# A graph network with routed experts on one core: closing drains, maxima over partitions, look-ups, opening order and edge count

## The chip, the core and the metric

The kernel runs on one core of one Trainium2 chip, as one program. The metric is the device time of one execution in microseconds, as the median of several runs. The engines are named as in the profile: PE (TensorE matmul), PEld (TensorE weight load), DVE (VectorE), ACT (ScalarE), POOL (GpSimd) and SP (SyncE, which here issues DMAs only). A "q" behind a name is that engine's sequencer. POOL also issues the indirect DMAs, that is, the gathers and scatters by row index.

## The reference, cut to what matters

There are 3125 nodes with 256 features each, and 50000 edges sorted by `dst`. Four blocks follow each other, each added to `x` after a layer norm of `x`:

```python
# 1 two graph convolutions
h = segment_sum((h @ W)[src] * edge_weight[:, None], dst)          # twice
# 2 top-1 routing to 8 experts with a capacity, experts D -> F -> D
y = expert[idx](x) * prob * kept
# 3 two attention layers over the same edges plus self-loops, 4 heads and then 1 head
e = leaky_relu(es[src] + ed[dst]); w = exp(e - max_over_dst(e))
out = segment_sum(h[src] * (w / den[dst]), dst)
# 4 scores from one more attention layer, over 32768 other edges, 4 heads of 4 numbers
agg = segment_sum(h[src] * alpha, dst) + b_gat
scores = layernorm(agg).reshape(M, 4, 4).mean(1)                   # heads averaged
top2 -> softmax -> out = sum_e g[e] * (gelu(x @ W1[e] + b1[e]) @ W2[e] + b2[e])   # 4 experts, dense
```

## The kernel before, in words

The nodes lie in 25 tiles of 128 partitions. The program is a row of stages. Each stage is a `Phase` (its buffers and semaphores) with one `Block` in it: each engine has its own list of instructions, the order is the written order, and engines wait for each other by semaphores. A `Block` ends with a drain on each engine and a barrier. Behind that the `Phase` clears its semaphores from GpSimd (line 82), with a drain of its own ahead of the clearing, and all engines meet in a second barrier (line 83). In order of time the stages are c0 and c1 (function `convolve`), p1 between them (`project`), rt (routing), ex (experts), p2, t2 (attention, 4 heads), p3, t3 (attention, 1 head), gatep, and la (`last_stage`).

**The four edge passes (c0, c1, t2, t3).** The edges are cut into 56 blocks of 7 groups of 128. `gather_rows` lets GpSimd issue 392 indirect DMAs, one for each group, into a ring of seven blocks:

```python
for b in range(NBLK):
    if b >= DEPTH:
        pool.wait_ge(s_free, b - DEPTH + 1)
    for j in range(B):
        # indirect DMA of 128 rows of the table into G[:, b % DEPTH, j, :]
```

DVE builds a 128x128 one-hot matrix for each group (`place`, lines 1033 and 1036), PE multiplies it with the gathered rows (line 1076), and DVE adds the result to the tile of the destination (`add`, line 1043). c0 has two things besides: `Opening` normalises x (moments on DVE, square root and scaling on ACT, five turns of five tiles), stores the scaled rows as the table `support` from which the gathers read, and makes the index tables; `CountEdges` counts the 32768 edges of the last stage for each destination tile. Both run ahead of the first `place` on DVE and ahead of the first pass matmul on PE. The counted edges are put into order by 256 indirect writes (line 975), spread over rt, ex, p2 and p3 by the cuts `PUTS = (16, 206, 220)`.

**The maxima over partitions.** The attention layers take exp against a bound: the maximum of `es` over all nodes. With 4 heads, `SelfLoops` finds it by a transpose on TensorE, a reduction on DVE and a small matmul with ones. With 1 head (t3) and in the last stage GpSimd does it by `partition_all_reduce` (lines 1117 and 2061).

**The last stage.** The dense experts are 20 items (5 turns of tiles by 4 experts). Each is two calls of `first_layer` (line 2332; 8 matmuls a call, which the trace records as 16), ACT's gelu, then two calls of `second_layer` (line 2370; 8 and 12 matmuls, recorded as 16 and 24). Beside it 20 blocks of 14 groups of edges run: GpSimd gathers rows (line 2069), PE looks up the destination's term (`find`, line 2344: three words loaded from memory into PE's registers, then 14 matmuls whose tile numbers are register values), DVE weighs (lines 2148 to 2181), PE sums (`sums`, line 2357), and DVE adds the sums to `gacc` by tile (`collect`, line 2194). A call number k runs from 0 to 83; block b's `sums` stands behind call `due(b)` and its `find` four calls earlier. Behind the last block DVE computes norm, scores and gates (lines 2231 to 2273) with a square root and an exp from ACT, and then mixes the items into x (line 2286), 100 times for 25 tiles by 4 experts.

Of the kernel before, what the change touches and what calls it, by code (L numbers as in the profile page):

```python
# [5 lines left out]
P = 128  # L6
D = 256
# [12 lines left out]
DEPTH = 7  # L20
SLACK = 4
# [12 lines left out]
PUTS = (16, 206, 220)  # L34
# [113 lines left out]
def project(nc, m, name, kind, w, cols, heads=0, table=None, first=None, gat=0, bias=None, scales=(), puts=None, on_act=0, order=None, fetch=None):  # L148
# [18 lines left out]
    with Phase(nc, name) as f:  # L167
# [46 lines left out]
        with nc.Block() as block:  # L214
# [265 lines left out]
def gather_rows(pool, m, G, table, s_rows, s_free, loops=None):  # L480

    for b in range(NBLK):
        if b == 1 and loops is not None:
            loops.gpsimd(pool)
        if b >= DEPTH:
            pool.wait_ge(s_free, b - DEPTH + 1)
        for j in range(B):
            pool.indirect_dma_start(  # L488
                out=G[:, b % DEPTH, j, :], out_offset=None, in_=table[:, :],
                in_offset=bass.IndirectOffsetOnAxis(ap=m.src[:, b, j:j + 1], axis=0),  # L490
            ).then_inc(s_rows[b % DEPTH], 16)


class Opening:
# [3 lines left out]
    def __init__(self, nc, f, m, A, S, hot, table):  # L498
        self.m, self.A, self.table = m, A, table
# [41 lines left out]
        self.s_wt = f.sem("p_wt")  # L541
        self.s_wc = f.sem("p_wc")
# [3 lines left out]
    def sync(self, sp, m):  # L546
# [32 lines left out]
    def scalar(self, act, m):  # L579
        for i in range(TURNS):  # L580
# [22 lines left out]
    def vector(self, v, m):  # L603
# [3 lines left out]
        v.memset(raw[:, 0, :], 0).then_inc(self.s_fill, 1)  # L607
        v.memset(raw[:, 1, :], NP_ - 1).then_inc(self.s_fill, 1)
        v.memset(rawf[:, 2, :], 0.0).then_inc(self.s_fill, 1)
# [5 lines left out]
        v.wait_ge(self.s_edge, 6 * 16)  # L615
        step(v.tensor_copy(rawf[:, 0:2, :], raw))
        v.wait_ge(self.s_iota, 2)
        step(v.tensor_scalar(m.ident[:], m.iota[:, 0:P], m.pcol[:, 0:1], None, ALU.is_equal))
        v.sem_inc(self.s_row, 1)
# [27 lines left out]
        moments(0)  # L647
        column(0)
        scaled(0)
        for i in range(1, TURNS):  # L650
            moments(i)
            if i < 3:
                column(i)
            scaled(i)

# [57 lines left out]
        v.wait_ge(self.s_tab, 16 * TURNS)  # L713
# [122 lines left out]
class CountEdges:  # L836
# [21 lines left out]
    def load(self, eng, m):  # L858
        for k in range(2):
            eng.dma_start(self.raw[:, k, :], self.A["L1_ffn_edge_index"][k].rearrange("(p c) -> p c", p=P)).then_inc(self.s_edge, 16)  # L860

# [118 lines left out]
def convolve(nc, m, name, table, extra, into, fresh):  # L980


    with Phase(nc, name) as f:
# [3 lines left out]
        s_zero = f.sem("zero")  # L987
# [8 lines left out]
        with nc.Block() as block:  # L996
# [21 lines left out]
            def _(v):  # L1018
                for x in beside:
                    x.vector(v, m)  # L1020
                if fresh:
                    v.memset(into[:], 0.0).then_inc(s_zero, 1)
                    v.wait_ge(s_zero, 1)

# [26 lines left out]
                with v.Fori(1, turns) as i:  # L1051
                    t, b = visit_turn(nc, v, m, i)
                    place(2 * i, 0, t[1], b[0])
                    add(2 * i - 1, 1, t[0])
                    place(2 * i + 1, 1, t[2], b[1])
                    add(2 * i, 0, t[1])
# [4 lines left out]
            def _(pe):  # L1061
                for x in beside:
# [5 lines left out]
                with pe.Fori(0, turns) as i:  # L1068
                    t, b = visit_turn(nc, pe, m, i)
                    for p in range(2):  # L1070
                        n = 2 * i + p
                        pe.wait_ge(s_ready, b[p] + 1)
                        pe.wait_ge(s_S, n + 1)

                        for j in range(B):
                            ins = pe.matmul(m.ps[:, p, 0:D], S[:, p, j, :], G[:, ds(b[p] % DEPTH, 1), j, :],  # L1076
                                            start=(j == 0), stop=(j == B - 1))
                        ins.then_inc(s_mm, 1)


class SelfLoops:
# [4 lines left out]
    def __init__(self, f, m, hc, H, loops, at):  # L1086
# [8 lines left out]
        self.s_tops = f.sem("ltops")  # L1095
# [8 lines left out]
    def tensor(self, pe, m):  # L1104
        if self.H == 1:
            return
# [5 lines left out]

    def gpsimd(self, pool):
        if self.H > 1:
            return
        pool.wait_ge(self.s_top, 1)
        pool.partition_all_reduce(self.tops[:], self.top[:], P, bass.bass_isa.ReduceOp.max).then_inc(self.s_tops, 1)
# [5 lines left out]
    def vector(self, v, m):  # L1123
# [8 lines left out]
        if H > 1:  # L1132
            v.wait_ge(self.s_turn, 1)
            step(v.tensor_reduce(self.flat[:], m.ps[0:H, 6, 0:P], X_, ALU.max))
            step(v.tensor_scalar(self.diag[:], m.ident[0:H, 0:H], self.flat[:, 0:1], None, ALU.mult))
            v.sem_inc(self.s_diag, 1)
            v.wait_ge(self.s_wide, 1)
            step(v.tensor_copy(self.tops[:], m.ps[:, 7, 0:H]))
        else:
            v.wait_ge(self.s_tops, 1)  # L1140
# [28 lines left out]
def attend(nc, m, name, H, table, late):  # L1169
# [11 lines left out]
    with Phase(nc, name) as f:  # L1181
# [32 lines left out]
        with nc.Block() as block:  # L1214
# [9 lines left out]
            def _(pool):  # L1224
                gather_rows(pool, m, G, table, s_rows, s_free, loops)
# [1244 lines left out]
```

## Time and profile before

| | |
|---|---|
| median of three runs | 3060.26 us (3052.61 to 3063.36) |
| the profiled execution | 3059.35 us, its span 3057.5 us |
| mean granted TensorE clock | 0.853 |
| PE busy | 2136.9 us (70%) |
| POOL busy | 2087.6 us (68%) |
| DVE busy | 1665.3 us (54%) |
| ACT busy | 569.1 us (19%) |

The shares are means over stages that differ: in the edge passes POOL issues one gather after the other, in the last stage PE is nearly always at work. Times in the rows below count from the start of the span. In a group of rows "idle before" is what the engine waited just ahead of such an instruction, and behind the arrow stands what ended it; "issue" is a wait for nothing that the profile shows.

### The profile page before, as it was taken

What the parts mean: (1) busy time and instruction counts of PE and PEld (TensorE: products, weight loads), DVE (VectorE), ACT (ScalarE), POOL (GpSimd) and SP (SyncE); (2) the same over time, 40 slices, a digit from 0 to 9 for tenths busy, and PEclk for the clock granted to TensorE, in tenths of its full rate; (3) what the DMA queues carried; (4) which work ended last, traced back from release to release, by engine and by line L of the source; (5) the groups of instructions that cost most, each with busy time, mean ns of one, the idle gap of its engine ahead of it and who ended that gap; (6) DMA issues with size and microseconds to landing.
All of it is one profiled execution on the core that took longest, in us unless ns stands there. A gap on an engine that the chain in (4) does not pass through costs nothing. (4 is left out here: it accounts for less than half of the span.)

```text
span 3057.5 us, 43699 instructions
## 1 busy us (share of the span) xinstructions
PE 2136.9 (70%) x9289; PEld 1651.9 (54%) x9290; DVE 1665.3 (54%) x5805; ACT 569.1 (19%) x1998; POOL 2087.6 (68%) x2168
## 2 busy tenths in 40 slices
PE   2576666476666659994567767546666777999996
PEld 1465555365554546663355555435555556777774
DVE  6653334754343443214666667656655656466667
ACT  2000000200000032122455555430000004221121
POOL 4777777377777757776777777567777771777750
PEclk9998888788888859996798888778988886899998
DMA  5333333433333332324544445234545543222213
GB/s 154 102 104 104 105 104 105 149 113 104 105 105 105 105 128 83 107 65 83 137 130 131 132 129 132 75 90 129 132 129 131 132 128 97 66 54 58 43 14 111
DMA packets 175239, 321.76 MB, mean 105 GB/s; under 512 B 47748, under 2 KB 116930, under 8 KB 174762
## 3 DMA queue, kind: packets, MB, share of 16 engines
q0 software_dynamic: 94816, 217.12, 27.3%
q1 hardware_dynamic: 75396, 95.27, 9.9%
q10 hardware_dynamic: 4934, 8.35, 0.8%
q8 instruction: 31, 0.51, 0.1%
q14 instruction: 62, 0.51, 0.1%
HBM read 286.59 MB, written 34.00 MB: 105 GB/s over the span
## 5 line engine op out<-in xcount | busy, mean ns | idle before, releaser
L488 POOL DMA_INDIRECT c_G<-support,src_t x784 | 751.5, 959 | 305.6 <-issue 238.1
L488 POOL DMA_INDIRECT t_G<-atable,src_t x784 | 755.5, 964 | 256.4 <-issue 238.2
L1076 PE MATMUL ps<-c_G,c_S 128*128 x2240 | 621.5, 443 | 338.4 <-SPq L470 210.2
L1076 PEld LDWEIGHTS ps<-c_G,c_S 128*128 128x128 f32 x2240 | 495.0, 225 | 464.6 <-issue 380.2
L1402 PE MATMUL ps<-t_G,t_S 128*128 x1120 | 316.3, 442 | 70.6 <-DVE t_S L1323 70.5
L1402 PE MATMUL ps<-t_M,t_S 128*128 128x260 f32 x1120 | 330.1, 457 | 38.6 <-DVE t_M L1345 26.0
L2069 POOL DMA_INDIRECT la_G<-gtable,last_lst x280 | 273.1, 975 | 91.2 <-issue 85.1
L1036 DVE TENSOR_SCALAR c_S<-iota,c_dw 128x128 f32 x1120 | 306.2, 364 | 42.8 <-DVE c_dw L1033 42.8
L975 POOL DMA_INDIRECT fsorted<-rec,put x256 | 254.3, 993 | 86.5 <-issue 79.9
L1402 PEld LDWEIGHTS ps<-t_G,t_S 128*128 128x128 f32 x1120 | 242.8, 223 | 117.1 <-issue 75.6
L1402 PEld LDWEIGHTS ps<-t_M,t_S 128*128 128x128 f32 x1120 | 251.5, 231 | 90.3 <-issue 42.7
L1250 ACT ACTIVATE t_M<-t_G,t_wt 128x64 f32 x960 | 237.6, 333 | 0.0
L1388 PE MATMUL ps<-EDB,t_ST 128*128 x1148 | 54.1, 171 | 239.1 <-DVE t_ST L1273 136.4
L1388 PEld LDWEIGHTS ps<-EDB,t_ST 128*128 128x128 bf16 x1148 | 45.3, 97 | 287.5 <-issue 277.6
L2370 PE MATMUL ps<-last_w,ACC 128*128 128x256 f32 x800 | 191.8, 401 | 11.9 <-DVE la_ys L2205 11.9
L2332 PE MATMUL ps<-XN,last_w 128*128 128x320 f32 (+1 forms) x640 | 188.4, 453 | 1.3 <-ACT ACC L2100 1.3
L2370 PEld LDWEIGHTS ps<-last_w,ACC 128*128 128x128 f32 x800 | 159.8, 202 | 36.8 <-issue 12.2
L2332 PEld LDWEIGHTS ps<-XN,last_w 128*128 128x128 f32 x640 | 126.7, 202 | 52.3 <-issue 9.4
L1323 DVE TENSOR_SCALAR t_S<-iota,t_dw,t_wt 128x128 f32<-128x128 f32 x560 | 150.4, 354 | 0.0
L2100 ACT ACTIVATE ACC<-ps,la_b 128x320 f32<-128x320 f32 (+1 forms) x160 | 83.3, 521 | 332.8 <-PE ps L2332 332.8
L1043 DVE TENSOR_TENSOR X<-X,ps 128x256 f32 x80 | 33.4, 418 | 178.9 <-PE ps L1076 178.6
L1043 DVE TENSOR_TENSOR ACC<-ACC,ps 128x256 f32 x80 | 33.4, 418 | 160.6 <-PE ps L1076 160.4
(371 smaller groups left out, 2454.5 us busy)
## 6 DMA issues: line engine op xcount, KB each, us to landing
t_rows<-drows SPq DMA_DIRECT2D x112, 224.0 KB, 3.3
ew<-in_L_ffn_w_dram SPq DMA_DIRECT2D x16, 1024.0 KB
c_G<-support,src_t POOLq DMA_INDIRECT x784, 2.8
t_G<-atable,src_t POOLq DMA_INDIRECT x784
la_rows<-frows SPq DMA_DIRECT2D x20, 448.0 KB
support<-ACC SPq DMA_DIRECT2D x9, 640.0 KB, 3.3
ymix<-la_ys SPq DMA_DIRECT2D x8, 640.0 KB, 3.6
la_G<-gtable,last_lst POOLq DMA_INDIRECT x280, 2.4
```

Source lines behind the costliest of these rows:

```text
L488: pool.indirect_dma_start(out=G[:, b % DEPTH, j, :], out_offset=None, in_=table[:, :], in_offset=bass.IndirectOffsetOnAxis(ap=m.src[:, b, ...
L975: pool.indirect_dma_start(out=m.fsorted[:, :], out_offset=bass.IndirectOffsetOnAxis(ap=m.put[:, c:c + 1], axis=0), in_=m.rec[:, c, :], in_ ...
L1036: ins = v.tensor_scalar(S[:, p, j, :], m.iota[:, ds(P * t, P)], dw[:, p, 0, j:j + 1], dw[:, p, 1, j:j + 1], ALU.is_equal, ALU.mult)
L1076: ins = pe.matmul(m.ps[:, p, 0:D], S[:, p, j, :], G[:, ds(b[p] % DEPTH, 1), j, :], start=(j == 0), stop=(j == B - 1))
L1250: ins = act.activation(M[:, p, j:j + 1, C * h:C * h + C], G[:, ds(q, 1), j, C * h:C * h + C], ACT.Copy, scale=wt[:, p, j, h:h + 1])
L1323: ins = v.tensor_scalar(S[:, p, j, :], m.iota[:, 0:P], dw[:, p, j:j + 1], wt[:, p, j, 0:1], ALU.is_equal, ALU.mult)
L1388: ins = pe.matmul(m.ps[:, 2 + p, j * 6 * H:(j + 1) * 6 * H], ST[:, p, j, :], m.EDB[:, ds(t, 1), 0:6 * H], start=True, stop=True)
L1402: ins = pe.matmul(m.ps[:, p, 0:W], S[:, p, j, :], row, start=(j == 0), stop=(j == B - 1))
L2069: pool.indirect_dma_start(out=G[:, q, j, :], out_offset=None, in_=m.gtable[:, :], in_offset=bass.IndirectOffsetOnAxis(ap=lst[:, c, 0:1].bi ...
L2100: act.activation(hid[:, n % 2, g_, hf * HW:hf * HW + cols], m.ps[:, 1 + k % 2, 0:cols], ACT.Gelu, bias=b1[:, FT * e + g_:FT * e + g_ + 1]) ...
L2332: ins = pe.matmul(m.ps[:, 1 + k_ % 2, 0:cols], w1[:, e, k, g_ * P:(g_ + 1) * P], m.XT[:, i, k, HW * hf:HW * hf + cols], start=(k == 0), st ...
L2370: ins = pe.matmul(m.ps[:, 3 + k, (j - j0) * D:(j - j0 + 1) * D], hid[:, n % 2, g_, j * P:(j + 1) * P], w2[:, e, g_, :], start=(g_ == 0), s ...
```

## The change

Seven things are changed. (1) All blocks are built without GpSimd's drain at their end; the drain ahead of the semaphore clearing and the one in the barrier stay. (2) In `Opening`, DVE begins with the moments of x; the casts of the edge lists, the identity and the three index columns stand behind them; three memsets are cut to the part of the lists that no load fills. ACT takes the next turn's square root ahead of its fifth scaling. The load of the last stage's edge list moves from ACT's DMA queue to SP's. The accumulator is set to zero by an ACT copy and not by a DVE memset. (3) `CountEdges` runs on DVE and PE after the eighth turn of the pass. (4) `SelfLoops` with one head and the last stage find the maximum on TensorE. (5) `PUTS` moves: 16 puts in rt, 186 and not 190 in ex, 16 and not 14 in p2, 38 and not 36 in p3. (6) In the last stage `find` is a generator: `first_layer` and `second_layer` take its next piece (a word, or a pair of look-ups) after each of their matmuls; `due` moves from 7..69 to 8..78. (7) At the end of the last stage `collect` adds in turn to two accumulators, the scores' scale and bias are brought ahead of or behind the reduction over heads, ACT's table loads stand ahead of the waits, and the results of the items stand ahead of the mixing.

```diff
-        with nc.Block() as block:
+        with nc.Block(no_gpsimd_drain=True) as block:
...
-PUTS = (16, 206, 220)
+PUTS = (16, 202, 218)
...
+        self.count.fetch(sp)
...
+        root(0)
         for i in range(TURNS):
             act.wait_ge(self.s_rc, 2 * i + 2)
-            for t in range(U * i, U * i + U):
+            for j in range(U):
+                t = U * i + j
                 act.activation(m.ACC[:, t, 0:D], m.X[:, t, :], ACT.Identity, bias=self.nmr[:, t:t + 1],
                                scale=m.rstd[:, t:t + 1]).then_inc(self.s_xa, 1)
+                if j == U - 2 and i + 1 < TURNS:
+                    root(i + 1)
+        act.wait_ge(self.s_tab, 16 * TURNS)
+        act.copy(m.ACC[:], m.ACCX[:, T:T + 1, 0:1].broadcast_to([P, T, D + GH])).then_inc(self.s_zero, 1)
...
-        moments(0)
-        column(0)
-        scaled(0)
-        for i in range(1, TURNS):
+        for i in range(TURNS):
             moments(i)
-            if i < 3:
-                column(i)
             scaled(i)
+        v.wait_ge(self.s_edge, 6 * 16)
+        step(v.tensor_copy(rawf[:, 0:2, :], raw))
...
+        for k in range(3):
+            column(k)
...
+                for lo, hi, x in zip([1] + cuts, cuts + [turns], between + [None]):
+                    with v.Fori(lo, hi) as i:
...
+                    if x is not None:
+                        x.vector(v, m)
...
-        pool.wait_ge(self.s_top, 1)
-        pool.partition_all_reduce(self.tops[:], self.top[:], P, bass.bass_isa.ReduceOp.max).then_inc(self.s_tops, 1)
...
+                pe.transpose(m.ps[0:H, 0, 0:P], top[:], m.ident[:]).then_inc(s_turn, 1)
+                pe.wait_ge(s_diag, 1)
+                pe.matmul(m.ps[:, 0, P:P + H], m.ones[0:H, :], diag[:], start=True, stop=True).then_inc(s_wide, 1)
...
-    return 7 + (29 * b + 8) // 9
+    return 8 + (11 * b + 2) // 3
...
+                            if k == 1:
+                                ins.then_inc(s_up, 1)
+                            next(between, None)
...
                 def find(b):
-                    tiles = tile_words(nc, pe, m, b)
+                    words = tile_words(nc, pe, m, b)
+                    tiles = []
+                    for w in range(FWORDS):
+                        tiles += next(words)
+                        yield
...
-                    ins.then_inc(s_ed, 1)
+                        if j == FB - 1:
+                            ins.then_inc(s_ed, 1)
+                        elif j % 2:
+                            yield
...
+                act.activation(ready[:, 0:1], m.pen[:, 0:1], ACT.Sqrt, scale=0.0)
                 act.wait_ge(s_var, 1)
                 act.activation(sd[:], sd[:], ACT.Sqrt).then_inc(s_sd, 1)
+                act.activation(ready[:, 1:2], m.pen[:, 0:1], ACT.Exp, scale=0.0)
...
+                        to = (gacc, gacc2)[j % 2]
+                        v.tensor_tensor(to[:, ds(tiles[j], 1), :], to[:, ds(tiles[j], 1), :], tmp[:, j:j + 1, :],
                                         ALU.add).then_inc(s_g, 1)
```

Two places show the order that comes of it. The first is TensorE at the first block of look-ups in the last stage. Before, the rows of line 1835 (a word loaded into registers) and of line 2344 (the look-ups, with the register arithmetic that stands as ISA) follow each other without a matmul of the experts (line 2332) between them:

```order
L2332 MATMUL ps<-XN,last_w 128x320 x16
L1835 TENSOR_LOAD words
L1835 ISA x2
L1835 TENSOR_LOAD words
L1835 ISA x2
L1835 TENSOR_LOAD words
L1835 ISA x2
L2344 ISA
L2344 MATMUL ps<-EDB,la_ST 128x24
L2344 ISA
L2344 MATMUL ps<-EDB,la_ST 128x24
L2344 ISA
```

Of the change, the same block (now lines 1837, 2365 and 2347), from its second word:

```order
L2347 MATMUL ps<-XN,last_w 128x320
L1837 TENSOR_LOAD words
L1837 ISA x2
L2347 MATMUL ps<-XN,last_w 128x320
L2365 ISA
L2365 MATMUL ps<-EDB,la_ST 128x24
L2365 ISA
L2365 MATMUL ps<-EDB,la_ST 128x24
L2347 MATMUL ps<-XN,last_w 128x320
L2365 ISA
L2365 MATMUL ps<-EDB,la_ST 128x24
```

Each word and each pair of look-ups now has one matmul of the experts ahead of it; a call of `first_layer` has only 8 matmuls, so the last six look-ups of such a block still stand together.

The second place is VectorE in the opening of c0: moments (`BN_STATS`, `BN_AGGR`), the scale and shift of a turn, and the index column `src_t` that the gathers read. Before:

```order
L616 CAST XN<-XN 56x1792
L618 TENSOR_SCALAR ident<-iota,pcol 128x128
L624 BN_STATS c_p_st<-X 128x6 x5
L627 BN_AGGR c_p_mv<-c_p_st 128x2 x5
L629 TENSOR_SCALAR rstd<-c_p_mv 128x5
L630 COPY mean<-c_p_mv 128x5
L644 CAST src_t<-ps 128x7x56
L636 RECIPROCAL rstd<-rstd 128x5
```

Of the change, from the fifth turn on:

```order
L630 BN_STATS c_p_st<-X 128x6 x5
L633 BN_AGGR c_p_mv<-c_p_st 128x2 x5
L635 TENSOR_SCALAR rstd<-c_p_mv 128x5
L636 COPY mean<-c_p_mv 128x5
L642 RECIPROCAL rstd<-rstd 128x5
L644 SCALAR_TENSOR_TENSOR c_p_nmr<-mean,rstd 128x5
L657 CAST XN<-XN 56x1792
L659 TENSOR_SCALAR ident<-iota,pcol 128x128
L650 CAST src_t<-ps 128x7x56
L650 COPY dw_t<-ps 128x7x56 x2
```

The cast of the edge lists and the columns stood ahead of and inside the first turn; they now stand behind the last one.

## Rows read from the trace of the kernel before

**Rows 1.** The page: the span, and two groups of POOL's indirect DMAs.

```profile
span 3057.5 us, 43699 instructions
...
L488 POOL DMA_INDIRECT c_G<-support,src_t x784 | 751.5, 959 | 305.6 <-issue 238.1
...
L975 POOL DMA_INDIRECT fsorted<-rec,put x256 | 254.3, 993 | 86.5 <-issue 79.9
```

**Rows 2.** Timeline, end of c0: start, duration, instruction, idle before.

```profile
537.24 0.95 POOL L488 DMA_INDIRECT c_G<-support,src_t  x1 [0.31 <-issue]
...
541.13 3.28 PE L1076 MATMUL ps<-c_G,c_S 128*128 x14 [3.18 <-SPq L470]
```

**Rows 3.** POOL's drains by line: durations ns min/median/max, first and last start us.

```profile
L996 POOLq DRAIN  x2: 21952/21954/21955, 523.2 to 1054.7; - x2
...
L1214 POOLq DRAIN  x2: 22142/22142/22143, 1940.8 to 2521.7; - x2
...
L1487 POOLq DRAIN  x1: 3403/3403/3403, 1136.8 to 1136.8; - x1
...
L1693 POOLq DRAIN  x1: 6342/6342/6342, 1391.3 to 1391.3; - x1
...
L2008 POOLq DRAIN  x1: 24574/24574/24574, 2941.3 to 2941.3; - x1
...
L82 POOLq DRAIN  x11: 83/99/141, 545.3 to 3056.8; - x11
```

**Rows 4.** Drains of line 214: two rows of p2, then one of p3.

```profile
L214 POOLq DRAIN  x1: 3234/3234/3234, 1450.0 to 1450.0; - x1
L214 SPq DRAIN  x1: 7/7/7, 1456.6 to 1456.6; - x1
...
L214 POOLq DRAIN  x1: 2989/2989/2989, 2030.2 to 2030.2; - x1
```

**Rows 5.** Timeline, opening of c0, by engine.

```profile
13.88 1.08 DVE L616 CAST XN<-XN 56x1792 f32<-56x1792 int32 x1 [8.86 <-DMA XN<-in_edge_weight_dram]
...
28.22 1.73 DVE L624 BATCH_NORM_STATS2 c_p_st<-X 128x6 f32<-128x256 f32 x5
...
31.46 2.57 ACT L586 ACTIVATE ACC<-X,c_p_nmr,rstd 128x256 f32<-128x256 f32 x5 [0.46 <-DVE c_p_nmr L638]
...
38.76 1.93 POOL L488 DMA_INDIRECT c_G<-support,src_t  x1 [26.23 <-DMA support<-ACC]
```

**Rows 6.** DMA view, 0 to 40 us: what moved in each of 40 slices.

```profile
GB/s 0 14 73 347 376 340 321 365 307 246 242 230 243 299 315 248 59 24 14 0 0 0 223 347 85 161 358 144 92 348 215 52 349 254 12 350 243 242 386 361
```

**Rows 7.** POOL's gathers from 71.5 to 90.5 us, while DVE counts edges.

```profile
L488 POOL DMA_INDIRECT c_G<-support,src_t x15 | 14.7, 977 | 4.6 <-issue 4.6
```

**Rows 8.** Timeline of c0, behind the first 49 gathers.

```profile
107.36 0.95 POOL L488 DMA_INDIRECT c_G<-support,src_t  x1 [2.11 <-SPq L451]
```

**Rows 9.** Timeline, start of t3, POOL and then DVE.

```profile
2049.33 0.38 POOL L1117 PARTITION_ALL_REDUCE t_ltops<-t_ltop  x1 [6.12 <-issue]
...
2049.74 0.20 DVE L1142 TENSOR_TENSOR EDU<-EDU,t_ltops 128x25 f32<-128x25 f32 x1 [15.07 <-POOL t_ltops L1117]
```

**Rows 10.** Windows of la: stretch, its us, PE busy, granted clock, DMA.

```profile
2765.45:2769.92 4.47, 4.47 (x17) 1.00 0.10 8
2769.92:2773.29 3.37, 2.46 (x15) 0.82 0.21 37
2773.29:2780.46 7.17, 7.17 (x18) 0.61 0.34 91
```

**Rows 11.** Timeline, end of la, POOL and DVE.

```profile
2955.68 0.94 POOL L2069 DMA_INDIRECT la_G<-gtable,last_lst  x1 [0.30 <-issue]
...
2974.44 1.09 DVE L2187 TENSOR_REDUCE ACC<-ps 128x140 f32<-128x420 f32 x2 [7.39 <-PE ps L2357]
...
2992.98 0.32 DVE L2245 RECIPROCAL la_sd<-la_sd 128x25 f32<-128x25 f32 x1 [6.26 <-ACT la_sd L2093]
...
3048.31 2.07 DVE L2286 SCALAR_TENSOR_TENSOR X<-XN,gate,X 128x256 f32<-128x256 f32 x5
```

More of the change, by code:

```diff
@@ L1 @@
+import itertools
 from contextlib import ExitStack
@@ L20 @@
 DEPTH = 7
+PART = 8
 SLACK = 4
@@ L579, in scalar, with root @@
     def scalar(self, act, m):
-        for i in range(TURNS):
+        def root(i):
             r = m.rstd[:, U * i:U * i + U]
@@ L856, in gpsimd, with fetch, load @@
         pass
-    def load(self, eng, m):
+    def fetch(self, eng):
         for k in range(2):
             eng.dma_start(self.raw[:, k, :], self.A["L1_ffn_edge_index"][k].rearrange("(p c) -> p c", p=P)).then_inc(self.s_edge, 16)
+    def load(self, eng, m):
+        pass
     def vector(self, v, m):
@@ L995, in convolve @@
         beside = extra(f, S)
-        with nc.Block() as block:
+        first = [x for k, x in enumerate(beside) if k not in later]
+        between = [x for k, x in enumerate(beside) if k in later]
+        cuts = [PART * (k + 1) for k in range(len(between))]
+        with nc.Block(no_gpsimd_drain=True) as block:
             @block.sync
@@ L1018, in _ @@
             def _(v):
-                for x in beside:
+                for x in first:
                     x.vector(v, m)
-                if fresh:
-                    v.memset(into[:], 0.0).then_inc(s_zero, 1)
-                    v.wait_ge(s_zero, 1)
                 v.sem_inc(s_add, 1)
@@ L1061, in _ @@
             def _(pe):
-                for x in beside:
+                for x in first:
                     x.tensor(pe, m)
@@ L1066, in _ @@
                 turns = visit_turns(pe, m)
[L1068 to L1078, printed above, removed]
+                for lo, hi, x in zip([0] + cuts, cuts + [turns], between + [None]):
+                    with pe.Fori(lo, hi) as i:
+                        t, b = visit_turn(nc, pe, m, i)
+                        for p in range(2):
+                            n = 2 * i + p
+                            pe.wait_ge(s_ready, b[p] + 1)
+                            pe.wait_ge(s_S, n + 1)
+                            for j in range(B):
+                                ins = pe.matmul(m.ps[:, p, 0:D], S[:, p, j, :], G[:, ds(b[p] % DEPTH, 1), j, :],
+                                                start=(j == 0), stop=(j == B - 1))
+                            ins.then_inc(s_mm, 1)
+                    if x is not None:
+                        x.tensor(pe, m)
 class SelfLoops:
@@ L1213, in attend @@
         s_add = f.sem("add")
-        with nc.Block() as block:
+        with nc.Block(no_gpsimd_drain=True) as block:
             @block.sync
@@ L1485, in logits @@
             return m.ps[:, g, NEXP * (t - GROUPS[g][0]):NEXP * (t - GROUPS[g][0] + 1)]
-        with nc.Block() as block:
+        with nc.Block(no_gpsimd_drain=True) as block:
             @block.sync
@@ L1692, in experts @@
         last = CAP - 3 * P
-        with nc.Block() as block:
+        with nc.Block(no_gpsimd_drain=True) as block:
             @block.gpsimd
@@ L2006, in stored @@
             return m.ymix[e][CW * i:CW * (i + 1), :].rearrange("(t p) d -> p t d", p=P)
-        with nc.Block() as block:
+        with nc.Block(no_gpsimd_drain=True) as block:
             @block.sync
@@ L2359, in sums, with second_layer @@
                     ins.then_inc(s_mm, 1)
-                def second_layer(n, which):
+                def second_layer(n, which, between):
                     i, e = divmod(n, KEXP)
@@ L2371, in second_layer @@
                                                 w2[:, e, g_, :], start=(g_ == 0), stop=(g_ == FT - 1))
-                        ins.then_inc(s_dn, 1)
+                                if j == j0 + w - 1 and g_ == FT - 1:
+                                    ins.then_inc(s_dn, 1)
+                                next(between, None)
                 for k in range(4 * FNBLK + 4):
                     n, part = divmod(k, 4)
+                    between = itertools.chain.from_iterable(find(b) for b in range(FNBLK) if k == due(b) - 4)
                     if part < 2 and n < FNBLK:
-                        first_layer(n, part)
+                        first_layer(n, part, between)
                     if part == 2 and n:
-                        second_layer(n - 1, (0,))
+                        second_layer(n - 1, (0,), between)
                     if part == 3 and n:
-                        second_layer(n - 1, (1, 2))
+                        second_layer(n - 1, (1, 2), between)
+                    for _ in between:
+                        pass
                     for b in range(FNBLK):
-                        if k == due(b) - 4:
-                            find(b)
                         if k == due(b):
@@ L2391, in store_x @@
         s = f.sem("s")
-        with nc.Block() as block:
+        with nc.Block(no_gpsimd_drain=True) as block:
             @block.sync
@@ L2398, in _, with opening @@
                 sp.wait_ge(s, 32)
+def opening(nc, m, A, order, f, S):
+    count = CountEdges(f, order, A)
+    return Opening(nc, f, m, A, S, order.room, m.support[0], count), count
 def program(nc, A, out, upto=99):
```

136 lines of the change are left out of this document (64 added, 72 removed).

## The prediction

> **What bounds the kernel now.** I read the page's groups first, then the ends of the stages by timeline and by the drains' lines, then the opening, the start of t3 and the last stage. The four edge passes are paced by POOL: c0 and c1 issue 784 gathers of 0.96 us with 0.30 us of issue behind each, so 392 take 495 us a pass [rows 1], and the passes last 500 to 545 us. What comes before the first gather, or stops POOL between two, lengthens the program one for one. In c0 POOL starts at 38.76, released by the `support` store [rows 5]. In the last stage PE and POOL both work nearly throughout; at the end PE is later: DVE waits 7.39 us for PE's last `sums` and starts the closing chain at 2974.44, whose last mix ends at 3050.38 [rows 11].
>
> **(1) The drains.** Three short stages show what a closing drain costs when POOL is already idle: 3.40 us in rt, 3.23 in p2 and 2.99 in p3 [rows 3, 4]. The code issues 41, 39 and 36 indirect DMAs there (25 or none, and the puts), so it is 83 ns per DMA in each, as for work that is done at the drain. The drain of line 82, right behind it, takes 0.1 us [rows 3], as if nothing were left. I take it that this drain does the work when the first is gone. Then rt, p3 and ex, where the POOL drain ended last, stay as they were. Stages in which the drain ran beside other engines' last work lose that cover. In c0 the last gather ends at 538.19 and its rows are there when PE starts at 541.13 [rows 2]; the drain ends at 545.15 [rows 3], 4.0 us later, beside PE's and DVE's last visit. Behind the barrier these 4.0 us are exposed: 4 passes x 4.0 = 16. In p2 SP ends 3.4 us behind the drain's end, so its 3.2 us come on top [rows 4]. In la the drain ends 2941.3 + 24.57 = 2965.87, or 9.25 us behind the last gather's end at 2956.62 [rows 3, 11]; less the same 2.9 of landing, 6.3 us at the program's end. Sum **+25.5 us**. Bounds: nothing, if the work need not be done or is done beside the barrier; upward, the whole recorded lengths of 22, 22, 22, 22, 24.6 and 3.2, that is 116. Those long drains began while gathers were still queued, so most of them is waiting; I take the value worked out from the short stages.
>
> **(2) The opening.** DVE stands still 8.86 us until 13.88 for the edge lists and only then begins x's moments [rows 5]. x itself comes in with the transfers that die down between slices 15 and 18 [rows 6], so the last turn can begin at about 18.5. The last turn took from 28.22 to 34.03 (moments, then root, then scaling on ACT), and POOL started 4.73 us later [rows 5]. So 18.5 + 5.8 + 4.7 = 29.0; with ACT's earlier turns, which follow each other at about 2.8, and the transfers' order changed by the moved load, I take 29.7: **-9.0 us**. Bounds: -5, if the index column (now behind the moments, some 2 us of DVE plus PE's transposes) comes last, and -10. The zeroing moves to ACT, which is idle there.
>
> **(3) The count.** POOL stands 2.11 us at gather 49 because no block is free yet: the first visits wait behind the count [rows 8]. With the count behind turn 8 the first visit comes before the ring is full, and POOL saves 2.11 - 0.30 = **-1.8 us**. The count, some 18 us on DVE, now pauses the visits in mid-pass; the ring holds 7 blocks of 8.8 us, of which the visits are then one or two behind. If that cover is gone, POOL would stop for up to 9 us. While DVE counted before, POOL's 15 gathers took 977 ns, against 959 over all [rows 1, 7]: 0.3 us in all. The Trainium skill ("SBUF — State Buffer", Who interferes with whom) says that DVE's copies, casts and tensor-scalar operations in two-port modes lock GpSimd out while they run. By that rule the moved count would take up to its 18 us from POOL, and the total would be 3063; the row is this same work beside the same gathers, so by the row it costs nothing.
>
> **(4) The maxima.** In t3 POOL idles 6.12 us around a 0.38 us reduction between two gathers [rows 9]. Taken out, with the usual 0.30 in its place and 0.2 behind it: **-6.4 us**. DVE's 15.07 us wait there goes too, which only gives slack. In la POOL's reduction was on no queue and DVE's five added steps and two PE trips cost about 1.3 us at the start.
>
> **(5) The puts.** A put takes (254.3 + 79.9) / 256 = 1.3 us [rows 1]. Four fewer in ex, which ends with POOL: -5.2, and 0.3 of drain: **-5.5 us**. Two more in p2 lie under SP's 3.4 us [rows 4]. Two more in p3, which ends with POOL's drain: between 0 and +2.8, I take **+1.4**.
>
> **(6, 7) The last stage.** Around a block of look-ups behind a first layer PE loses 3.37 us, at a granted clock of 0.82; the next half layer runs at 0.61, partly at the lower of the two levels (1.2 GHz), and takes 7.17 instead of 4.47 [rows 10]. 13 of the 20 blocks stand so. I estimate that a spread block costs 1.6 to 2.6 us: the register arithmetic then runs under the experts' matmuls, but three words and seven switches of tile remain, and six look-ups of most blocks still stand together. PE saves 20 to 45 us of its own, but POOL's gathers do not go faster: the last ends at 2956.6 [rows 11], about 2958 with the later start; 2.9 for landing as in c0 [rows 2] and an estimated 3.4 for weighing and `sums` put the chain's start at 2964 at the earliest. That is -10 against 2974.44 [rows 11]; at the other end, since `due` is nine calls later (over 4 us each, [rows 10]), PE could need until 2978: +3.5. Behind it, the chain of 75.9 us loses the 6.26 us wait for ACT's square root less 0.5 [rows 11], about 1.3 in the adds, 0.9 in the scores, 4 for results computed ahead and 2 of waits for PE: -14. Both with the 1.3 of (4): between -23 and -9; I take **-19**, nearer to POOL's end, since the tail's part rests on rows and PE's excess per block has half-speed stretches to give back.
>
> **The sum**, against the profiled execution: 3059.35 + 25.5 - 9.0 - 1.8 - 6.4 - 5.5 + 1.4 - 19 = 3044.6, say **3045**. The median of the runs shown is 0.9 us above that execution, which is less than their spread. About 0.3% (9 us) is what a measurement of this kernel can tell from no change, so faster means below 3051.
>
> **The rivals.** *Drains that are owed to nobody.* If line 82's drain stays at 0.1 us, the 25.5 is gone: 3019. If also rt, ex and p3, which ended with the drain, lose its 3.4, 6.3 and 3.0 [rows 3, 4], it is 3006. For it: nothing in the trace shows what a drain is for when all data has landed. Against it: the same 83 ns per DMA in three stages, also in p3 where POOL had been idle.
>
> *Look-ups that cost as much when spread.* If each switch between the two kinds of matmul stalls PE as the block did, la gives 5 us at most: 3059, within 0.3%. For it: the loads of words still stand in PE's queue, and each first-layer matmul waits on ACT, so the sequencer can't run far ahead. Against it: the seven blocks behind a second layer are cheaper already.
>
> *Drains exposed in full.* If the drain behind the barrier takes what the long drains took, +116 in place of +25.5: 3135, slower. It decides from about 50 us of exposed drain on, 8 to 9 us for each pass and la, which is more than twice the 4.0 that I read there. For it: 22 us stand in the rows [rows 3]; against it: they began some 15 us before the last gather was out.
>
> **How the numbers follow.** I give the forecast 0.56, free drains 0.25, la without gain 0.14, drains in full 0.05. The range reaches down to the second rival figure of the free drains and up to la without gain, less its last us or two: 3005 to 3057; the forecast's own range, from the bounds of la, opening and p3, is 3037 to 3056. Faster: most of the forecast (0.50), all of the free drains (0.25), a little of the third (0.03): 0.78. Same: 0.16. Slower: the full drains and a bit of the look-ups: 0.06.
>
> **What would show it.** In the profile after, line 82's drains (0.1 us now) should read about 4 us in the passes, 3 in rt, p2 and p3, 6 in ex and la; 0.1 there means the first rival, 20 the third. POOL's first gather in c0 should start near 30, the gap at gather 49 be gone, and no new wait longer than 2 us stand near turn 8. t3 should show no hole behind its seventh gather. In la the windows around a block should show a granted clock near 1.00 in the half layer behind it, and DVE's chain should begin between 2963 and 2978 less the shift of the earlier stages. The forecast is wrong if line 82 shows other lengths, or if la's chain begins later than before relative to its stage's start.

## The result, and the profile after

The changed kernel takes 3000.2 us (median of 4 runs, 2997.97 to 3004.68) against 3061.29 for the kernel before (median of 4, 3052.61 to 3063.36), which is 61 us less. The measured ratio is 0.9821, interval 0.9804 to 0.9838, or some 55 us; it is not the quotient of these two medians, which is 0.980. In the experiments below the kernel before has medians of 3052.6 to 3055.8, and the changed kernel, run again, is 50 us below it (`e0_after_again`). So the gain is 50 to 61 us where 15 were forecast, and 3000.2 lies 5 us below the range. The profiled execution took 3004.68 us with a span of 3002.9; a second profile of the same kernel (`e0_after_again`) has a span of 3000.7.

POOL clears the semaphores of a stage at its end, and the times of these eleven clearings in the trace cut the span into stages. In us:

| stage | before | after | after, second profile | forecast of the change |
|---|---|---|---|---|
| c0 | 545.5 | 538.3 | 535.5 | -10.8 + 4.0 |
| p1 and c1 | 531.5 | 531.9 | 535.9 | +4.0 |
| rt | 63.6 | 60.1 | 60.0 | 0 |
| ex | 257.4 | 245.6 | 245.1 | -5.5 |
| p2 | 58.9 | 58.8 | 59.6 | +3.2 |
| t2 | 515.7 | 513.9 | 513.4 | +4.0 |
| p3 | 60.9 | 59.0 | 58.7 | +1.4 |
| t3 | 514.2 | 508.4 | 508.2 | -6.4 + 4.0 |
| gatep | 42.0 | 42.1 | 42.1 | 0 |
| la | 467.2 | 444.3 | 441.3 | -19.0 + 6.3 |

Between the two profiles of one kernel single stages differ by up to 4 us; that is what a stage's number is worth here.

The clearing drain of the changed kernel, now line 84, by its line's view (durations in ns min/median/max, first and last start in us):

```profile
L84 POOLq DRAIN  x11: 77/87/136, 538.1 to 3002.1; - x11
```

It is as short as it was [rows 3], in all eleven stages. The work that was to come back there doesn't come back. The closing drain's 3.4 us in rt and 3.0 in p3, and most of the 6.3 in ex, are simply gone; e12 below has this edit alone.

The timeline of the changed kernel at five places: the opening of c0 (line 630 is the moments, 585 the root, 592 the scaling), the eighth gather of t3, the last block of la, the wait for ACT's square root (line 2265), and the last mix:

```profile
5.37 1.73 DVE L630 BATCH_NORM_STATS2 c_p_st<-X 128x6 f32<-128x256 f32 x5 [2.48 <-DMA X<-in_x_dram]
...
11.09 0.21 ACT L585 ACTIVATE rstd<-rstd 128x5 f32<-128x5 f32 x1
...
22.61 3.12 ACT L592 ACTIVATE ACC<-X,c_p_nmr,rstd 128x256 f32<-128x256 f32 x6
...
30.45 1.08 POOL L488 DMA_INDIRECT c_G<-support,src_t  x1 [26.60 <-DMA support<-ACC]
...
2017.43 0.95 POOL L488 DMA_INDIRECT t_G<-atable,src_t  x1 [0.30 <-issue]
...
2929.00 0.28 DVE L2176 TENSOR_TENSOR la_eb<-la_eb,la_G 128x112 f32<-128x112 f32 x1 [3.85 <-DMA la_G<-gtable,last_lst]
...
2933.90 1.10 DVE L2201 TENSOR_REDUCE ACC<-ps 128x140 f32<-128x420 f32 x2 [1.96 <-PE ps L2381]
...
2947.66 0.30 DVE L2265 RECIPROCAL la_sd<-la_sd 128x25 f32<-128x25 f32 x1
...
2993.53 2.07 DVE L2304 SCALAR_TENSOR_TENSOR X<-XN,gate,X 128x256 f32<-128x256 f32 x5
```

POOL's first gather comes at 30.45 and not at 38.76 [rows 5]; between the seventh and eighth gathers of t3 lie the usual 0.30 us and not the hole of 6.1 [rows 9]; the wait of 6.26 us for the square root [rows 11] has gone altogether; and the chain from the last `sums` to the last mix's end takes 2995.60 - 2933.90 = 61.7 us where it took 75.9 [rows 11]. The row at 2929.00 shows what la's last block now waits for: the rows that POOL gathers. DVE's lists of waits in la say the same of the whole stage (us in all, times, longest); the first two rows are of the changed kernel, the other two of the kernel before:

```profile
DVE la_eb L2176 <- DMA la_G<-gtable,last_lst: 58.3, 16, 6.1
DVE ACC L2201 <- PE ps L2381: 37.9, 15, 5.0
...
DVE ACC L2187 <- PE ps L2357: 34.9, 14, 7.4
...
DVE la_eb L2162 <- DMA la_G<-gtable,last_lst: 6.6, 1, 6.6
```

The waits for PE's sums did not go; those for gathered rows came on top. The last sums now come 7.6 us behind the end of POOL's last gather, where it was 17.8 before.

Windows of PE: la ahead of the last sums, in the changed kernel and in the kernel before, then the last visit of c0 in the changed kernel (stretch, us, PE busy, granted clock, DMA share, GB/s). The last row is that visit's matmuls in the second profile, by its timeline:

```profile
2568.00:2933.00 365.00, 354.71 (x1910) 0.99 0.23 50
...
2600.00:2974.00 374.00, 360.65 (x1750) 0.93 0.22 47
...
532.19:537.16 4.97, 4.97 (x14) 0.66 0.00 0
...
531.12 3.28 PE L1089 MATMUL ps<-c_G,c_S 128*128 x14 [0.44 <-SPq L472]
```

In la the mean granted clock is 0.99 and was 0.93; a half layer behind a block ran at 0.61 before [rows 10]. The last visit of c0 ran in part at the lower level in this execution, and its 14 matmuls took 4.97 us against 3.28 before [rows 2]: 1.7 us of c0 that belong to no edit. The second profile has them at 3.28 us, and c0 is 2.8 us shorter there.

### The profile page after: what moved, and what is told of

Read it like the earlier page. It is cut to its first block and busy times, and to the rows that moved or that the text cites. A ratio compares the mean times of both kernels' runs of the same rounds, so it can differ in the third digit from the quotient of the medians.

```text
span 3002.9 us, 43756 instructions
## 1 busy us (share of the span) xinstructions
PE 2088.5 (70%) x9295; PEld 1617.9 (54%) x9296; DVE 1662.8 (55%) x5814; ACT 574.1 (19%) x2000; POOL 2085.2 (69%) x2166
## 5 line engine op out<-in xcount | busy, mean ns | idle before, releaser
L1089 PE MATMUL ps<-c_G,c_S 128*128 x2240 | 614.9, 439 | 345.3 <-SPq L472 236.6
L2394 PEld LDWEIGHTS ps<-last_w,ACC 128*128 128x128 f32 x800 | 149.0, 194 | 26.2 <-issue 7.1
L2347 PEld LDWEIGHTS ps<-XN,last_w 128*128 128x128 f32 x640 | 117.1, 192 | 42.6 <-ACT ACC L2100 4.3
```

Source lines behind the costliest of these rows:

```text
L2347: ins = pe.matmul(m.ps[:, 1 + k_ % 2, 0:cols], w1[:, e, k, g_ * P:(g_ + 1) * P], m.XT[:, i, k, HW * hf:HW * hf + cols], start=(k == 0), st ...
L2394: ins = pe.matmul(m.ps[:, 3 + k, (j - j0) * D:(j - j0 + 1) * D], hid[:, n % 2, g_, j * P:(j + 1) * P], w2[:, e, g_, :], start=(g_ == 0), s ...
```

## The experiments

All start from the changed kernel unless the heading says otherwise. A ratio is to runs of the kernel before on the same chip. Stage lengths are taken as above, and `...` marks what is left out of an edit.

### The drains

**e1: the closing drains back.**

```diff
-        with nc.Block(no_gpsimd_drain=True) as block:
+        with nc.Block() as block:
...
```

The same in all seven places.

> The changed kernel with GpSimd's closing drains put back in all blocks. Theory A (the 83 ns per indirect DMA are a cost of the closing drain itself and are owed to nobody without it): rt +3.4, ex +6.1, p3 +3.2 us, the four passes, p2 and la the same within 2 us, in all 12 to 13 us more than the changed kernel (about 3013). Theory B (without the drain the work is done somewhere else, beside other work or in the next stage's gathers): the three stages get longer by as much, but others get shorter, so that the sum is under 6 us.

3015.15 us, ratio 0.9863 (0.9846 to 0.9879). rt 63.8, ex 251.0, p2 61.6 and p3 61.4 are 3.8, 5.4, 2.8 and 2.5 us above the first profile of the changed kernel, 14 us in all; the passes are not longer, and la's 445.1 is 0.9 above the first profile and 3.8 above the second, within what a stage's number is worth. This is theory A, with p2 added: its last put ends 2.7 us later than in the kernel before, and POOL's drain now ends last there.

**e12, from the kernel before: only the drains removed.**

```diff
-        with nc.Block() as block:
+        with nc.Block(no_gpsimd_drain=True) as block:
...
```

The same in all seven places.

> The kernel before without GpSimd's closing drains, and nothing else changed. Theory A (a closing drain's 83 ns per DMA is owed only where a plain drain stands; the clearing drain doesn't ask for it): rt -3.4, ex -6.3, p3 -3.0 us, all other stages the same within 2 us, in all 12 to 13 us below the kernel before, a ratio near 0.996. Rival (what was forecast: the clearing drain takes the work over and the passes lose their cover): 35 to 50 us above the kernel before, as with a plain drain behind the barrier.

3040.87 us, ratio 0.9957 (0.9943 to 0.9971), so 13 us below the kernel before: rt 60.1 (-3.5), ex 249.2 (-8.2, of which 1.9 are puts that took less time each), p3 57.6 (-3.3), p2 57.7 (-1.2). t2 is 4.1 shorter, which theory A does not have; in the other profiles but that of e2 it is 511.8 to 514.2, so the 515.7 before stands at the long end. The clearing drain is still short:

```profile
L82 POOLq DRAIN  x11: 78/87/136, 543.7 to 3034.2; - x11
```

The edit alone gains what theory A says, and the forecast's sign for it was wrong.

**e2: a plain drain behind the barrier.**

```diff
     def __exit__(self, *a):
         self.ctx.close()
+        self.nc.gpsimd.drain()
         self.nc.clear_and_free_semaphores(self.sems)
```

> The changed kernel with one plain GpSimd drain behind the block's barrier, ahead of the drain that clears the semaphores. Theory A (a plain drain goes through the DMAs issued since the last one at 83 ns each, whenever it comes; the clearing drain doesn't): 3.4 us in rt and p2, 6.1 in ex, 3.2 in p3, about 4 in each of the four passes and 4 to 6 in la, all of it behind the barrier and so exposed: +34 to +37 us on the changed kernel, about 3035, near what was forecast. Theory B (the work is done in the background once all engines have met): the drain takes 0.1 us everywhere and the time is that of the changed kernel within 0.3%.

3056.23 us, ratio 1.0002 (0.9992 to 1.0013): one instruction eats the whole gain. Its rows for rt, t2 and p3:

```profile
L84 POOLq DRAIN  x1: 3406/3406/3406, 1142.5 to 1142.5; - x1
...
L84 POOLq DRAIN  x1: 6908/6908/6908, 1970.5 to 1970.5; - x1
...
L84 POOLq DRAIN  x1: 3152/3152/3152, 2035.5 to 2035.5; - x1
```

41 and 38 indirect DMAs at 3.41 and 3.15 us are 83 ns each again. In each pass it takes 6.9 us and in la 9.2, in all 52.8 us over nine stages, though the last packet of these DMAs had ended and all engines had met. In la it began 75.6 us behind the end of POOL's last gather (2965.35). So the work is tied to a plain drain, not to time and not to the place. The clearing drain, which stands right behind it here and alone in the changed kernel, does not ask for it. The expected sum of 34 to 37 was too low since I had taken 2.9 us of landing off the passes' drains: 6.9 us is also the whole time from the last gather's end to the drain's end in c0 before [rows 2, 3], as 9.2 us is in la [rows 3, 11]. The landing ran beside the drain's work.

### The opening and the count

**e7: the edge lists first.** The cast and the identity stand ahead of the moments again:

```diff
+        v.wait_ge(self.s_edge, 6 * 16)
+        step(v.tensor_copy(rawf[:, 0:2, :], raw))
...
         for i in range(TURNS):
             moments(i)
             scaled(i)
-        v.wait_ge(self.s_edge, 6 * 16)
-        step(v.tensor_copy(rawf[:, 0:2, :], raw))
```

> The changed kernel with DVE's cast of the edge lists and the identity ahead of x's moments again. If the order on DVE is what the opening gains by, the first turn's root begins near 17.7 and not near 11, and POOL's first gather and all of c0 come 6 to 7 us later. Rival: the gain is from the edge-list load that left ACT's queue and the root taken ahead of the fifth scaling; then c0 is less than 3 us longer.

3006.45 us, ratio 0.9848 (0.9828 to 0.9868); c0 is 543.5 us, 5.2 and 8.0 above the two profiles of the changed kernel. From its timeline:

```profile
16.43 0.21 ACT L585 ACTIVATE rstd<-rstd 128x5 f32<-128x5 f32 x1 [6.08 <-DVE rstd L640]
...
35.80 1.17 POOL L488 DMA_INDIRECT c_G<-support,src_t  x1 [31.96 <-DMA support<-ACC]
```

The first root begins 5.3 us later than at 11.09, and POOL's first gather comes 5.4 to 6.0 us later than in the two profiles of the changed kernel; the last gather's end moves by 4.3 to 5.2. Of the 8 to 9 us by which POOL starts earlier, 5 to 6 are the order on DVE; the rest, some 3, is left to the earlier root and the moved load, which were not parted.

**e5: the count first again.**

```diff
-m.ACCX, (1,))
+m.ACCX)
```

> The changed kernel with the edge count back ahead of the first visit. By the forecast's step (3) the stall of POOL at the 49th gather comes back, c0 +1.8 us. Rival: the zeroing's move to ACT (5.7 us off DVE) alone lets the first visit come before the ring is full, and c0 stays the same within 1 us.

3001.69 us, ratio 0.9821 (0.9805 to 0.9838). c0 is 535.2 us, and no gather waits longer than the usual 0.3 us. With the zeroing on ACT the count's move gains nothing: the rival.

**e8: the count first, and the zeroing on DVE behind it.**

```diff
-        act.copy(m.ACC[:], m.ACCX[:, T:T + 1, 0:1].broadcast_to([P, T, D + GH])).then_inc(self.s_zero, 1)
...
+                if name == "c0":
+                    v.memset(into[:], 0.0).then_inc(s_zeroed, 1)
...
```

> The changed kernel with the edge count ahead of the first visit and the zeroing of the accumulator back on DVE behind it. The count alone cost nothing (c0 the same within 0.1 us). If it is the sum of both on DVE that overruns POOL's ring, POOL stalls at its 49th gather for 5 to 7 us (the first visit comes 5.7 us later than with the count alone, and the ring fills 8 us earlier than in the kernel before) and c0 is 5 to 7 us longer than the changed kernel's. Rival: the stall is the 2 us of the kernel before again, whose cause would then lie elsewhere.

3005.33 us, ratio 0.9843 (0.9827 to 0.986), c0 539.75. POOL behind its 49th gather:

```profile
96.18 0.94 POOL L488 DMA_INDIRECT c_G<-support,src_t  x1 [0.30 <-issue]
101.96 0.94 POOL L488 DMA_INDIRECT c_G<-support,src_t  x1 [4.83 <-SPq L453]
```

The stall is back and larger than the 2.11 us of before [rows 8], since POOL starts earlier. It costs 4.5 us, just under the 5 to 7 expected. So the stall is the count and the zeroing together on DVE. The zeroing on ACT is enough to hide it (e5); the count's move with the zeroing left on DVE was not run.

### The maximum over partitions

**e6: la's maximum on POOL again**, t3's on TensorE.

```diff
+                pool.wait_ge(s_top, 1)
+                pool.partition_all_reduce(tops[:], top[:], P, bass.bass_isa.ReduceOp.max).then_inc(s_wide, 1)
                 pool.wait_ge(s_tab, 16)
...
```

> The changed kernel with the last stage's maximum over partitions back on GpSimd; t3's stays on TensorE, so this is now the only such operation in the program. Theory F (the 6.1 us ahead of the reduction in t3 are paid by the first such operation of a program, whichever stage it stands in): POOL stands some 6 us ahead of it in la, the first gather there comes about 4 us later than in the changed kernel and la is about 4 us longer. Theory G (the 6.1 us belonged to t3's place between gathers; in la the reduction is as quick as before): the first gather comes 1.2 us earlier and, since the gathers set la's pace, la is 1.2 us shorter.

3002.6 us, ratio 0.9835 (0.9819 to 0.9852), not to be told from the changed kernel's; la is 446.3 us (444.3 and 441.3 in the changed kernel). Its timeline at the start of la, and behind it the same reduction in the kernel before:

```profile
2552.89 0.33 DVE L2120 TENSOR_REDUCE la_top<-iota 128x4 f32<-128x100 f32 x1
...
2557.62 0.39 POOL L2068 PARTITION_ALL_REDUCE la_tops<-la_top  x1 [59.43 <-issue]
...
2558.04 0.26 DVE L2123 TENSOR_TENSOR iota<-iota,la_tops 128x100 f32<-128x100 f32 x1 [4.82 <-POOL la_tops L2068]
...
2563.93 1.19 POOL L2076 DMA_INDIRECT la_G<-gtable,last_lst  x1 [5.93 <-DMA gtable<-iota]
...
2591.96 0.39 POOL L2061 PARTITION_ALL_REDUCE la_tops<-la_top  x1 [55.00 <-DVE la_top L2112]
```

`top` is there at 2553.2, yet the reduction begins 4.4 us later; DVE waits 4.82 us. The first gather comes 12.8 us behind the stage's start, against 9.9 with TensorE and 8.8 in the kernel before. So the first gather moved by 2.9 us, not by the 4 of theory F, and la by 2 to 5, at the edge of what a stage's number tells. The reduction itself speaks for theory F: the first such operation of the program pays in both places where it was tried (6.12 us in t3 [rows 9], 4.4 here), and the second one of the kernel before, in la, began 0.1 us behind its input. What the first one waits for stayed open.

### The last stage

**e9, from the kernel before: only the look-ups spread** (the generator `find` and the `next(between, None)` of the change's diff, and nothing else).

> The kernel before with the look-ups spread between the experts' matmuls, and nothing else changed. If the blocks cost PE what was read (3.4 to 6 us each), PE gets ahead and the last sums come when the gathers allow, 8 to 9 us earlier in la; the closing chain and mixing keep their 76 us, so la is 8 to 9 us shorter and the total about 0.3% below the kernel before. Rival: the spread look-ups cost PE as much as before; la is the same within 2 us, and what la gained came from the later due times and the shorter end.

3045.38 us, ratio 0.9967 (0.9956 to 0.9979); la 457.4 us, 9.7 less. DVE's last reduction of sums comes 375.1 us behind the stage's start (384.7 before), so all of it is there, and the end is as long as it was (75.7 us). PE ahead of the last sums:

```profile
2600.00:2961.00 361.00, 329.58 (x1748) 0.95 0.22 48
```

About as many matmuls as before (1750) keep PE busy 31 us less, so the theory holds: PE gets ahead, and the gathers set the end. The granted clock brings little of this: its mean went only from 0.93 to 0.95. The last sums come as early here, at the old due times, as in the changed kernel (375.9 and 373.0 us behind the stage's start). So the later due times gain nothing up to there; what they and the seventh change each give to the closing chain was not run apart.

**e3: the look-ups together again**, at the new due times.

```diff
-                        first_layer(n, part, between)
+                        first_layer(n, part, iter(()))
...
```

> The changed kernel with each block's look-ups again together behind the call, the new due times kept. Theory P (PE sets when the last sums come; a block that stands together costs 3.4 to 6 us with a granted clock near 0.6 behind it): PE loses 35 to 45 us, the last sums come that much later, and la is 30 to 45 us longer. Rival G (the gathers set it, PE has that much slack): la is under 10 us longer.

3028.21 us, ratio 0.9904 (0.9887 to 0.992); la 470.0, 25.7 us above the first profile of the changed kernel (28.7 above the second). DVE waits for PE's sums 99.6 us in all 20 blocks:

```profile
DVE ACC L2201 <- PE ps L2381: 99.6, 20, 10.4
```

PE is the bound again, and the later due times now hurt: the last sums come 401.7 us behind the stage's start, 17 later than in the kernel before. The cost is a little under the 30 to 45 us expected, probably because some of PE's excess is covered by the waits for gathers that the changed kernel has.

### Two tries to go on

**e0: the changed kernel again**, beside the next two.

> The changed kernel itself once more, beside the next two on the same chip. If the long end of c0 in its profile (last visit at a granted clock of 0.66) was a matter of that execution, c0 is 535 to 536 us here and not 538, and the total 0.981 to 0.984 of the kernel before.

3002.38 us, ratio 0.9831 (0.9818 to 0.9845), c0 535.5, as expected.

**e10: puts in rt's gap, x's last turn loaded from POOL.**

```diff
-PUTS = (16, 202, 218)
+PUTS = (20, 204, 220)
...
-        act.dma_start(m.X[:, U * i:T - 1, :], x[U * P * i:(T - 1) * P, :].rearrange("(t p) d -> p t d", p=P)).then_inc(self.s_x[i], 16)
+        pool.dma_start(m.X[:, U * i:T - 1, :], x[U * P * i:(T - 1) * P, :].rearrange("(t p) d -> p t d", p=P)).then_inc(self.s_x[i], 16)
...
```

> The changed kernel with two edits that the traces point to: 20 puts and not 16 in rt, where POOL stands 5 us behind the 16th until the slots are known, 184 in ex, 16 in p2 and 36 in p3; and the loads of x's last turn issued by POOL, so that ACT's queue is free for the table load some 5 us earlier. Theory: rt the same, ex -2.4 us (SP's end is next there), p3 -1 to -2, and POOL's first gather in c0 1 to 2 us earlier, since x's last rows landed at 18.6 and its turn began at 20.2: 5 to 6 us less than the changed kernel. Rival: the puts in rt delay the scatter behind them, and x's last rows come later from POOL's queue, so that nothing is gained.

3004.38 us, ratio 0.9838 (0.9825 to 0.9852): nothing gained. ACT's first root comes earlier (7.74 for 11.09), but the second turn of x, which DVE did not wait for before, now comes late:

```profile
12.87 1.73 DVE L630 BATCH_NORM_STATS2 c_p_st<-X 128x6 f32<-128x256 f32 x5 [4.49 <-DMA X<-in_x_dram]
```

POOL's 512 KB, needed last, landed 9.1 us after their issue, while ACT's four loads took 13.8 us by the median (12.6 in e0); POOL's first gather comes at 31.66. The Trainium skill ("DMA: Bandwidth & Descriptors", Issuing engines are not separate DMA queues) says that DMAs of all issuing engines run on the same 16 engines and interleave; the row agrees. The four puts did fit into rt (60.3 us), but ex is 245.5 with two fewer, since its puts took 1.00 us each for 0.98 in e0, 3.8 us over all of them. Why was not followed.

**e11: the same, and one of five tiles of each mix on POOL.**

```diff
+                        pool.tensor_scalar(tmp_, mixable(i, e)[:, j, :], m.gate[:, t, e:e + 1], None, ALU.mult).then_inc(s_pm, 1)
+                        pool.wait_ge(s_pm, done[i, e])
+                        pool.tensor_tensor(m.X[:, t, :], m.X[:, t, :], tmp_, ALU.add).then_inc(s_xp, 1)
...
```

> The same with one of five tiles of each final mix on POOL (a product and a sum, 20 times), which is idle behind its last gather. Theory: DVE's 100 mixes become 80, its end comes 8 us earlier and la is 8 us shorter, if POOL needs less than 1.6 us for a tile. Rival: POOL's two operations take longer than 1.6 us together, or DVE's mixes, which read two tensors, slow down beside them; then POOL ends last and la is as long as before or longer.

3009.2 us, ratio 0.9856 (0.9841 to 0.9871), la 447.3, or 5.1 more than in e10. POOL needs 0.9 and 0.72 us and, with the gaps, 1.9 us a tile. DVE's mixes by their groups (busy us, mean ns of one), here and then in the kernel before:

```profile
L2329 DVE SCALAR_TENSOR_TENSOR X<-la_ys,gate,X 128x256 f32<-128x256 f32 x52 | 29.5, 635 | 0.2 <-DVE gate L2316 0.2
L2329 DVE SCALAR_TENSOR_TENSOR X<-XN,gate,X 128x256 f32<-128x256 f32 x28 | 16.9, 663 | 0.0
...
L2286 DVE SCALAR_TENSOR_TENSOR X<-la_ys,gate,X 128x256 f32<-128x256 f32 x65 | 26.3, 477 | 0.0
...
L2286 DVE SCALAR_TENSOR_TENSOR X<-XN,gate,X 128x256 f32<-128x256 f32 x35 | 14.4, 478 | 0.0
```

A mix's record is 0.64 to 0.66 us beside POOL against 0.48 alone. The records overlap, so in busy time a mix takes 0.58 us against 0.41: 80 mixes take 46.4 us where 100 took 40.7. This is the rival. The Trainium skill ("SBUF — State Buffer", Who interferes with whom) says that a DVE instruction with two inputs in SBUF contends with GpSimd instructions that read SBUF; this run agrees, and puts 0.17 us on it.

## Why the prediction was wrong

**(1) The drains: the step that failed.** "I take it that this drain does the work when the first is gone" is not so. Term +25.5; measured -13 for the edit alone (e12) and 10 to 14 for putting it back (e1). With -12.7, which is what the three stages' drains came to, the forecast's own sum is 3006 for the profiled execution, and that execution took 3004.7. This is the second figure of the first rival, which had been given a chance of 0.25. The evidence that I weighed against it, 83 ns per DMA even where POOL had been idle, was read rightly and shows that the closing drain does the work; it says nothing about whether another kind of drain would. That line 82's 0.1 us came from a list already emptied was a guess, and the trace before could not part it from the other reading. e2 shows that the forecast's mechanism exists, with another instruction, and is twice as dear as I had it.

**(2) The opening: right.** The first gather comes 8.3 us (30.45) to 9.0 us (29.80 in the second profile) earlier; term -9.0. e7 shows that most of it is the order on DVE. POOL then lost 1.7 us at its third and fourth gathers (1.47 and 2.10 us each), which now run beside DVE's table work; before, the first gather alone lost 1.0 there (1.93 us, [rows 5]). In both kernels seven later gathers of c0 take 1.15 to 2.26 us beside more of that work, some 4 us over the usual 0.95 in all, which no change touched.

**(3) The count: the size right, the edit not the one that was needed.** The stall of 1.8 us went, but e5 shows that it also goes without the count's move, by the zeroing on ACT alone, and e8 that it comes back when both stand on DVE ahead of the first visit. That the pause in mid-pass costs nothing was right: no gather waits for it, and the 15 gathers beside the moved count took 0.97 us by the mean. Together c0 lost 7.2 us in the profile and 10.0 in the second; the terms were -10.8.

**(4) The maxima: right.** t3 -5.8 to -6.0 for -6.4; la's first gather +1.2 for +1.3. By e6 the hole was a cost of the first such operation, not of t3's place.

**(5) The puts.** With drains in both, ex is 6.4 us shorter (e1 against before) for -5.5, p3 0.5 longer for +1.4, and p2 2.7 longer, where nothing was reckoned for its two puts. Without the drains p2's puts cost nothing that can be told (58.8 and 59.6 for 58.9).

**(6, 7) The last stage: the mechanism right, the size low.** -22.9 and -25.9 for -19, at and beyond the lower bound of -23. The closing chain gave 14.2 of the 14 reckoned. The last sums came 8.8 us earlier behind the stage's start (11.7 in the second profile): the gathers' end of the bounds, not the middle. By then PE has done nine calls more than before (`due` 78 for 69), and e3 and e9 show that it is the spreading that brings this. That half-speed stretches would give the time back was not the main part: in e9 PE saves 31 us, within the 20 to 45 reckoned, while its mean clock rises by 0.02.

**Against the range.** The spans of the two profiles are 54.6 and 56.8 us shorter than before. With 12.7 of that for the drains, the six other terms gave 41.9 and 44.1 us where 40.3 were reckoned. So 38 of the 40 us between the forecast of 3044.6 and the profiled 3004.7 are the drains. The forecast's own range of 3037 to 3056 does not follow from its bounds: those of la, opening and p3 add up to 3038 and 3060.

## What to carry to other kernels

Before a drain is called hidden or owed, put one where it must show: a single plain drain behind the barrier took 53 us here and told at once which instruction has the cost. A drain of 3 to 6 us that ends a short stage can be worth more than one of 22 us that runs beside other work. Small matmuls with register arithmetic belong between large ones, one pair at a time; then look at what feeds them, since the next bound (here the gathers) sets what more there is to gain.

## What the runs showed of the hardware

A plain drain on POOL costs 83 ns for each of 36 to 41 indirect DMAs since the last drain, after the last packet of them has ended; in the passes it is 6.9 us for 392 and in la 9.2 for 280, so not all of them count there, and which do stayed open. The drain that clears semaphores costs 0.1 us in the same place. No run here shows whether another program needs the closing drain. The first reduction over partitions on POOL waited 6.1 and 4.4 us in the two programs where it was read, the second one 0.1. And DVE's mixes slow from 0.41 to 0.58 us of busy time beside POOL's elementwise work.
